# First attention: the output product in three single passes with its two heads in turn, and two pieces of VectorE work placed elsewhere in the unit

### What is the reference?

```python
q = ln_lat @ Wq                                        # heads, dim_head = (16, 64)
kv = jnp.concatenate([xn, ln_lat], axis=1) @ Wkv
weight = jnp.einsum('bhld,bhnd->bhln', q * scale, k * scale)
weight = jnp.where(full_mask[:, None, None, :], weight, neg)
weight = jax.nn.softmax(weight.astype(jnp.float32), axis=-1)
out = jnp.einsum('bhln,bhnd->bhld', weight, v)
return out @ Wout                                      # x = x + this
```

### Which lines change?

The outputs' operands are split: `o_h` and `wop_h` are float32r copies made by ScalarE (where the float32 copies were made before), and VectorE computes the rests `o_l = po - o_h` and `wop_l = wo - wop_h`. An output is then the sum of three float32r products, `o_h wop_h + o_l wop_h + o_h wop_l`. The two heads' jobs of a pair are issued together, with the heads alternating; `cmax` is issued in the same way, and its two banks become ready at its end. The values of a unit wait for `o_l` instead of the copy. In `unit_order` the pair `m[8:10]` moves from ahead of `sum` to behind the first four tiles of values. VectorE takes `o_l` behind the maximum 5, and `wop_l` behind the maximum 11 of the second unit of a pair of heads.

```diff
-    first = [s[0], *m[0:2], ..., s[3], *m[6:8], s[4], *m[8:10], ("sum", 0), *v[0:4]]
-    second = [("inv", 0), s[5], *m[10:12], ...
+    first = [s[0], *m[0:2], ..., s[3], *m[6:8], s[4], ("sum", 0), *v[0:4]]
+    second = [*m[8:10], ("inv", 0), s[5], *m[10:12], ...
...
-                    nc.scalar.activation(o_raw[:, :], po[:, :], ACT.Copy).then_inc(o_copied, 1)
+                    nc.scalar.activation(o_h[:, :], po[:, :], ACT.Copy).then_inc(o_copied, 1)
...
+            def low_outputs(units):
+                dve.wait_ge(o_copied, units + 1)
+                nc.vector.tensor_tensor(o_l[:, :], po[:, :], f32(o_h[:, :]), ALU.subtract).then_inc(o_low, 1)
...
+                        if (kind, i) == ("max", 5):
+                            low_outputs(u)
+                        if j == 1 and (kind, i) == ("max", 11):
+                            dve.wait_ge(wop_done, p + 1)
+                            nc.vector.tensor_tensor(wop_l[:, :].unsqueeze(1), wo[:, ds(p, 1), :],
+                                                    f32(wop_h[:, :]).unsqueeze(1), ALU.subtract).then_inc(wop_low, 1)
...
-                    for tile in range(2):
-                        local = 2 * (i // 2) + tile
-                        last = pe.matmul(bank[:, tile * D:(tile + 1) * D], o_raw[rows, local * P:(local + 1) * P],
-                                         wop[rows, :], start=(tile == 0), stop=True, skip_group_check=True)
+            def head_pair(kind, i, slots, unit, kslot, units):
+                if kind == "cmax":
+                    for tile in range(4):
+                        for h in range(2):
+                            last = pe.matmul(side[slots[h]][:, tile * CP:(tile + 1) * CP],
+                                             qh[unit % 2][rows_of[h], tile * P:(tile + 1) * P],
+                                             kh[kslot][rows_of[h], S:S + CP],
+                                             start=(tile == 0), stop=True, skip_group_check=True)
+                            if tile == 3:
+                                last.then_inc(side_ready, 1)
+                else:
+                    pe.wait_ge(o_low, units + 1)
+                    for tile in range(2):
+                        local = i + tile
+                        for m, (o, w) in enumerate(((o_h, wop_h), (o_l, wop_h), (o_h, wop_l))):
+                            for h in range(2):
+                                last = pe.matmul(side[slots[h]][:, tile * D:(tile + 1) * D],
+                                                 o[rows_of[h], local * P:(local + 1) * P], w[rows_of[h], :],
+                                                 start=(tile == 0 and m == 0), stop=(m == 2), skip_group_check=True)
+                                if tile == 1 and m == 2:
+                                    last.then_inc(side_ready, 1)
...
-                                pe.wait_ge(o_copied, u + 1)
+                                pe.wait_ge(o_low, u + 1)
```

More of the change, by code:

```diff
@@ L431, in unit_order @@
     out = [("out", i) for i in range(4)]
-    first = [s[0], *m[0:2], s[1], *m[2:4], s[2], *m[4:6], *k[0], s[3], *m[6:8], s[4], *m[8:10], ("sum", 0), *v[0:4]]
-    second = [("inv", 0), s[5], *m[10:12], s[6], *m[12:14], *k[1], s[7], *m[14:16], *v[4:7]]
+    first = [s[0], *m[0:2], s[1], *m[2:4], s[2], *m[4:6], *k[0], s[3], *m[6:8], s[4], ("sum", 0), *v[0:4]]
+    second = [*m[8:10], ("inv", 0), s[5], *m[10:12], s[6], *m[12:14], *k[1], s[7], *m[14:16], *v[4:7]]
     third = [("cmax", 0), ("cmax", 1), s[8], ("turn", 0), *out[0:2], *k[2], ("q", (j + 2) % UNITS), *out[2:4], *v[7:9]]
@@ L467, in attention_phase @@
         wo = al.sb("wo", [P, PAIRS, D])
-        wop = al.sb("wop", [P, D])
+        wop_h = al.sb("wop_h", [P, D], F32R)
+        wop_l = al.sb("wop_l", [P, D], F32R)
         KW = S + CP
@@ L476, in attention_phase @@
         acc = [al.sb(f"acc{i}", [P, 2, TB]) for i in range(2)]
-        o_raw = al.sb("o_raw", [P, TB])
+        o_h = al.sb("o_h", [P, TB], F32R)
+        o_l = al.sb("o_l", [P, TB], F32R)
         o_inv = al.sb("o_inv", [P, 8])
@@ L497, in attention_phase @@
         wop_done = al.sem("wop_done")
+        wop_low = al.sem("wop_low")
+        o_low = al.sem("o_low")
         mask_in = al.sem("mask_in")
@@ L567, in _ @@
                 nc.gpsimd.memset(f32(qm[s][:, :]), 0.0).then_inc(qm_zero, 1)
-            nc.gpsimd.memset(wop[:, :], 0.0)
+            nc.gpsimd.memset(f32(wop_h[:, :]), 0.0)
+            nc.gpsimd.memset(f32(wop_l[:, :]), 0.0)
             nc.gpsimd.memset(acc[1][:, :, :], 1.0)
@@ L647, in _ @@
                                 act.wait_ge(side_ready, p * JOBS + (PRO + last_out[0] + 1))
-                                nc.scalar.activation(wop[:, :].unsqueeze(1), wo[:, ds(p, 1), :], ACT.Copy).then_inc(wop_done, 1)
+                                act.wait_ge(wop_low, p)
+                                nc.scalar.activation(wop_h[:, :].unsqueeze(1), wo[:, ds(p, 1), :], ACT.Copy).then_inc(wop_done, 1)
                             if j == 2 and i == 1:
@@ L664, in _ @@
             nc.vector.memset(keep[:, :, :], 0.0)
-            nc.vector.memset(o_raw[:, :], 0.0).then_inc(init_dve, 1)
+            nc.vector.memset(po[:, :], 0.0)
+            nc.vector.memset(f32(o_h[:, :]), 0.0)
+            nc.vector.memset(f32(o_l[:, :]), 0.0).then_inc(init_dve, 1)
             dve.wait_ge(mask_in, 32)
@@ L750, in _ @@
                         n += 1
+                        if (kind, i) == ("max", 5):
[4 more added lines that the diff above has]
+                                                    f32(wop_h[:, :]).unsqueeze(1), ALU.subtract).then_inc(wop_low, 1)
             end = PAIRS * JOBS + PRO
+            low_outputs(PAIRS * UNITS)
             job("sum", 0, end, 0, None, None, None)
@@ L785, in job @@
                                      kh[kslot][rows, half * TB:(half + 1) * TB], start=True, stop=True)
[L786 to L791, removed]
                 elif kind == "turn":
@@ L807, in job @@
                         last = pe.transpose(bank[:, t * P:(t + 1) * P], o_sum[:, t * P:(t + 1) * P], ident[:, :])
-                elif kind == "out":
-                    pe.wait_ge(o_copied, units + 1)
-                    rows = rows_of[i % 2]
-                    for tile in range(2):
-                        local = 2 * (i // 2) + tile
-                        last = pe.matmul(bank[:, tile * D:(tile + 1) * D], o_raw[rows, local * P:(local + 1) * P],
-                                         wop[rows, :], start=(tile == 0), stop=True, skip_group_check=True)
-                return last
+                return last
+            def head_pair(kind, i, slots, unit, kslot, units):
[10 more added lines that the diff above has]
+                    pe.wait_ge(o_low, units + 1)
+                    for tile in range(2):
+                        local = i + tile
[6 more added lines that the diff above has]
+                                    last.then_inc(side_ready, 1)
             def scores(j, t):
@@ L845, in _ @@
                     pe.wait_ge(side_done, PRO_SPLITS - 1)
+                if kind == "cmax":
+                    if i == 0:
+                        head_pair(kind, 0, (n % SIDE_BANKS, (n + 1) % SIDE_BANKS), 0, 0, None)
+                    continue
                 job(kind, i, n % SIDE_BANKS, i if kind == "q" else 0, 0, None, 1).then_inc(side_ready, 1)
@@ L867, in side_job @@
                     def side_job(kind, i, n):
+                        together = kind in ("cmax", "out")
+                        if together and i % 2:
+                            return
                         bank_free(n)
@@ L893, in side_job @@
                             if j == 1:
-                                pe.wait_ge(wop_done, p + 1)
-                        job(kind, i, n % SIDE_BANKS, unit, kslot, pslot, units).then_inc(side_ready, 1)
+                                pe.wait_ge(wop_low, p + 1)
+                        if together:
+                            head_pair(kind, i, (n % SIDE_BANKS, (n + 1) % SIDE_BANKS), unit, kslot, units)
+                        else:
+                            job(kind, i, n % SIDE_BANKS, unit, kslot, pslot, units).then_inc(side_ready, 1)
                     pe.wait_ge(row_in, u * 32 + 32)
@@ L915, in _ @@
             job("inv", 0, 1, 0, None, None, end + 1).then_inc(side_ready, 1)
[L916 to L919, removed]
+            for i in (0, 2):
+                pe.wait_ge(side_done, end + i + 1)
+                head_pair("out", i, ((2 + i) % SIDE_BANKS, (3 + i) % SIDE_BANKS), 0, None, PAIRS * UNITS)
 E = 8
```

### What does the profiler show before the change?

One profiled execution on the slowest core, in us unless ns is written; L12 is line 12 of the kernel. 1 busy time (PEld: TensorE's weight loads), 2 busy tenths in 40 slices (PEclk: granted clock), 3 DMA queues, 4 the chain that ended last, 5 costly groups with the idle time before them and its releaser, 6 DMA issues. The chain is left out here.

```text
span 1578.9 us, 24751 instructions
## 1 busy us (share of the span) xinstructions
PE 1337.8 (85%) x8338; PEld 830.5 (53%) x8349; DVE 978.9 (62%) x1751; ACT 688.1 (44%) x930; POOL 705.8 (45%) x323
## 2 busy tenths in 40 slices
PE   2969999999999999999999999979996676689008
PEld 2845555555555555555555555547665554468008
DVE  5255566565565566656556656563886689466884
ACT  4414434444343444443444434345553433347653
POOL 3205766757667577576676666632001332100100
PEclk9979999999999999999999999989997778889559
DMA  4430000000000000000000000032003000000001
GB/s 145 173 112 1 15 1 14 14 14 0 14 14 0 14 14 0 14 14 5 9 14 14 0 14 0 0 106 74 1 1 93 1 1 1 1 0 0 0 0 54
DMA packets 38111, 38.31 MB, mean 24 GB/s; under 512 B 2606, under 2 KB 34714, under 8 KB 38068
## 3 DMA queue, kind: packets, MB, share of 16 engines
q1 hardware_dynamic: 38068, 37.75, 7.3%
HBM read 26.49 MB, written 11.12 MB: 24 GB/s over the span
## 5 line engine op out<-in xcount | busy, mean ns | idle before, releaser
L590 POOL TENSOR_TENSOR att_acc<-att_acc,att_probs 128x1024 f32<-128x1024 f32 (+1 forms) x224 | 531.3, 2372 | 85.2 <-ACT att_probs L638 44.8
L694 DVE TENSOR_REDUCE att_mx<-att_side 128x1 f32<-128x512 f32 x528 | 339.2, 686 | 84.5 <-PE att_side L784 83.4
L638 ACT ACTIVATE att_probs<-att_sc 128x1024 f32<-128x1024 f32 x256 | 261.7, 1025 | 224.7 <-PE att_sc L825 215.7
L833 PE MATMUL att_po<-att_probs,att_v 128*64 128x512 f32 (+1 forms) x1152 | 268.4, 601 | 0.0
L585 POOL TENSOR_TENSOR att_acc<-att_probs 128x1024 f32<-128x1024 f32 x32 | 76.6, 2393 | 242.0 <-ACT att_probs L638 242.0
L833 PEld LDWEIGHTS att_po<-att_probs,att_v 128*64 128x64 f32 (+1 forms) x1152 | 74.2, 136 | 143.2 <-issue 133.3
L720 DVE SCALAR_TENSOR_TENSOR res_x<-att_side,att_o_inv,res_x 128x256 f32<-128x256 f32 x264 | 115.6, 479 | 35.7 <-PE att_side L813 25.4
L825 PE MATMUL att_sc<-att_qh,att_kh 64*128 64x512 f32 (+1 forms) x576 | 126.5, 434 | 5.1 <-ACT att_probs L638 3.3
L784 PE MATMUL att_side<-att_kh,att_qh 64*128 64x512 f32 x528 | 122.8, 461 | 6.5 <-DVE att_mx L694 5.4
L825 PE MATMUL att_sc<-att_qh,att_kl 64*128 64x512 f32 (+1 forms) x576 | 115.5, 396 | 0.0
L825 PE MATMUL att_sc<-att_qm,att_onesr 64*128 64x512 f32 (+1 forms) x576 | 114.6, 392 | 0.0
(11 more groups left out here) (308 smaller groups left out, 2447.7 us busy)
## 6 DMA issues: line engine op xcount, KB each, us to landing
v_scratch<-val_vs SPq DMA_DIRECT2D x16, 512.0 KB
att_v<-v_scratch SPq DMA_DIRECT2D x16, 512.0 KB
moe_raw<-w_upT SPq DMA_DIRECT2D x2, 1408.0 KB
res_x<-x SPq DMA_DIRECT2D x4, 512.0 KB, 6.4
moe_raw<-w_downT SPq DMA_DIRECT2D x2, 1024.0 KB, 7.5
out<-res_x SPq DMA_DIRECT2D x4, 512.0 KB, 2.9
att_qm<-att_maxrow SPq DMA_DIRECT2D x66, 2.0 KB
wv_raw<-L_xattn_Wkv SPq DMA_DIRECT2D x1, 1024.0 KB
```

What stands on the lines that cost most here:

```text
L590: nc.gpsimd.tensor_tensor(a[0:rows, :, :], a[0:rows, :, :], slot[0:rows, :, :], ALU.add).then_inc(acc_done, 1)
L638: nc.scalar.activation(dst, src, ACT.Exp).then_inc(exp_done, 1)
L694: nc.vector.tensor_reduce(mx[:, 4 * head + tile, half:half + 1], bank[:, :], AX.X, ALU.max).then_inc(side_done, 1)
L833: last = pe.matmul(po[rows_of[h], :], v[j // 2][0:rows, t, rows_of[h]], pr[0:rows, h, :], start=(t == 0), stop=(t == NKT - 1), skip_group_ ...
```

### What were the times without the change?

| What | Before |
|---|---|
| Time, median of 3 runs (lowest to highest) | 1577.65 us (1577.35 to 1579.54) |
| Profiled execution, its own time | 1580.72 us |
| Profiled execution, span | 1578.9 us |
| Busy over the span: TensorE matmul, weight load | 1337.8 us (85%), 830.5 us (53%) |
| Busy over the span: VectorE, ScalarE, GpSimd | 978.9 (62%), 688.1 (44%), 705.8 us (45%) |
| Stretch 400 to 534 us, in the first attention: TensorE matmul | 129.26 of 134 us, granted clock 1.00 |
| Same stretch: VectorE, ScalarE, GpSimd | 80.54, 55.98, 88.63 us |

### What happened to the run time?

Change in run time: +1.1%.

The kernel became slower by about 1%: 1594.93 us against 1577.5 us (medians of six executions each; the table before has the median of three), a ratio of 1.0109 with a 95% interval of 1.0083 to 1.0136. The profiled execution took 1592.66 us, its span was 1590.9 us.

A forecast was written before the change was run, and what follows sets the result against it. TensorE was taken to bound the first attention. Per unit, 0.65 us from outputs, minus 0.15 for context maxima, plus 0.18 for the wait, left about 0.68; over 32 units some 21 us, less small costs: 1557 us, range 1545 to 1570.

The forecast's parts named there:

- one new subtraction of about 0.69 us: On VectorE: the new subtraction takes about one maximum's 0.69 us, while TensorE does other work, ending before the values need it.
- The gain of the outputs: On TensorE: a pair of outputs, as twelve single-pass 64-row matmuls, falls from 1.16 to about 0.71 us, twice a unit.
- VectorE's emptying of the banks: In two units of four, the second outputs wait for banks emptied in four 480 ns steps; one 0.45 us gain lost.
- average of 0.65 us a unit: Outputs' gain left per unit after one of two 0.45 us gains is lost in two units of four.
- The context maxima: Becoming ready together, they delay the turned maxima by up to half of their 0.47 us; 0.15 us taken off.
- The wait ahead of the sums: On TensorE: the 0.18 us wait goes, as the fifth pair of maxima no longer stands there.
- 0.68 us a unit: Total gain forecast per unit in the first attention; over 32 units some 21 us, less small costs at the ends.
- what TensorE saves comes off the end: First attention: TensorE is busy 129 of 134 us, so its savings shorten the kernel as far as VectorE keeps up.
- The way to a slower time that the forecast named: Alternating heads' 64-row loads do not overlap, 0.11 us each; a pair takes 1.32 us; 1592 us; chance of slower 0.06.

### Why was the prediction wrong?

The forecast was 1557 us, a gain of 21 us; the measured time was 1594.93 us, 17 us slower than the kernel before.

**The main cause.** The change adds two subtractions to VectorE, and the forecast priced one. That step, one new subtraction of about 0.69 us which falls where TensorE does other work and ends before the values need it, holds for the rest of the outputs (`o_l`): it took 0.68 us and nothing waited for it. The rest of the weights (`wop_l`), once for a pair of heads, was not in the sum at all: its cost stood there as nothing, without a reason. It reads both operands from SBUF, while GpSimd runs an addition of 2.4 us that also reads SBUF, and it is held up until that addition ends: 2.26 us instead of 0.42 us. It stands between maxima whose banks TensorE needs next, so TensorE stood for 1.95 us, eight times in the kernel, and behind seven of these waits a stretch at half clock (1.2 GHz instead of 2.4) cost 1.69 us more (three tiles of values in 4.42 us instead of 2.73). Eight waits of 1.95 us and seven stretches of 1.69 us make 27 us.

What shows it: with GpSimd's addition left out at that moment and nothing else changed, the instruction took 0.42 us, TensorE's wait was gone, and one execution of the kernel took 1562.32 us. With the instruction moved to where VectorE is idle, the rest of the change as it is, the kernel took 1565.65 us, 29 us less than the change as it was made. With the instruction alone added to the kernel before, that kernel went to 1596.08 us, 20 us above the 1575.8 us that it took beside it. In the three traces in which it meets an addition, it ends shortly after the end of that addition, whenever it began:

| Kernel | starts after the addition's start | took | ends after the addition's start |
|---|---|---|---|
| the change | 0.39 us | 2.26 us | 2.65 us |
| the subtraction behind the sums | 1.29 us | 1.36 us | 2.65 us |
| the kernel before with the subtraction alone | 0.25 us | 2.41 us | 2.66 us |

Each line is of one pair of heads. The addition's own record is about 2.37 us long, and in all 24 cases of the three traces the subtraction ends 0.28 or 0.29 us after that record's end. The Trainium skill, in "SBUF — State Buffer", section "Who interferes with whom", states that a VectorE instruction with two SBUF inputs contends with a GpSimd instruction that reads SBUF. Its section "Summary: rules for kernel authors" states that in this case the second one to issue is fully blocked until the first finishes. The traces agree: 0.42 us alone, and otherwise until 0.28 or 0.29 us behind the end of the addition. A subtraction with one operand in PSUM started and ended inside an addition in 0.68 us, against 0.69 us without one.

**The gain of the outputs: right in kind, too large.** The forecast took 0.45 us from each pair of outputs, 1.16 to 0.71 us. The forecast took the price of a matmul from the context maxima, 0.059 us or 0.12 us for the two heads. The six passes do start every 0.12 us; but the first takes 0.19 us, and 0.24 us pass from the start of the last to the next job. A pair of outputs takes 0.91 us, a gain of 0.25 us for the first pair of the unit. For the second pair the gain is 0.16 us in the units with a third key projection, where it took 1.07 us before, and 0.23 us in the others, where it took 1.14.

**VectorE's emptying of the banks: the wait was right, the loss was not.** In the two units of four without a third key projection, the second pair of outputs needs the banks of the first, and the forecast counted one of the two gains as lost there. (Its average of 0.65 us a unit is 0.675 by its own terms, a difference of 0.8 us over 32 units.) The wait for these banks grew from 0.23 to 0.33 us, not by the whole gain. In the other two units the stretch from the third key projection to the query projection, which needs a bank of the same outputs, grew as much, from 0.91 to 1.01 us. So all units lost about 0.10 us, and those without the third key projection gained as much as the others.

**The context maxima.** A loss of 0.15 us a unit was taken off, because both heads' maxima become ready together at the end. With the heads in turn they took the same 0.47 us, and the matmul that turns the maxima into a row waited 0.22 us instead of 0.21.

**The wait ahead of the sums.** The forecast counted 0.18 us a unit for its end, as a pair of maxima no longer stands ahead of the sums. The wait went, but nothing was gained. The pair of maxima and the wait took 0.67 us there; the pair now costs 0.43 us behind the values, the scores behind it take 1.08 us instead of 1.04, the next pair of maxima 0.34 instead of 0.23, and the scores ahead of the sums 1.02 instead of 0.94: of 2.88 us for these pieces 2.87 are left.

**The sum.** In place of 0.68 us a unit, the change without its collision gives 0.35 to 0.42 us: 11.9 us over the 31 intervals between sums (882.6 to 870.7 us), little over half of the 21 us forecast, and 1565.65 us in the timing. That this lies within the range that was given is owed to the width of the range. That what TensorE saves comes off the end held: by the ratio of 0.9929 the time fell by about 11 us. The way to a slower time that the forecast named, weight loads of 0.11 us each when the heads alternate and 1592 us, did not occur: the passes start every 0.12 us for both heads together. That the measured 1594.93 us lies near it is chance.

### What carries over to other kernels?

List every instruction that a change adds, on each engine, also those that run once in four units, and look for each one at where its operands lie and what the other engines do at that moment. In this kernel an elementwise step of VectorE with two SBUF operands cost up to 2.4 us instead of 0.4 us while GpSimd was adding; with one operand in PSUM it cost nothing extra, and in a gap of VectorE the delay did not matter. When one phase of a loop is slower and the others are faster, measure the period of each phase first: here it named the guilty instruction before any experiment.

### What did the runs show of the hardware that was not expected?

A wait of 1.95 us of TensorE in the midst of dense work was followed by half clock in seven pairs of eight in the kernel after, and by full clock in the first pair. A wait of 2.10 us at nearly the same place of the kernel before, with the subtraction added, was followed by full clock in all eight pairs. So the length of the wait alone does not decide; what does was not settled here. The share of the half clock in the loss (seven times 1.69 us, about 12 of 27 us) is read from one traced execution. Its mean granted clock over the whole span was 0.934; the other five timed executions of the kernel after had 0.925 to 0.933, while the four of the kernel before with the subtraction had 0.938 or 0.939. That fits half clock behind these waits in all six, but does not show it: such a mean does not tell in which phase the clock fell, and the kernel before ranged from 0.933 to 0.939.
